# A graph and attention kernel: VectorE writes the row numbers of the indirect gathers, and the ring of gathered rows grows from two blocks to four

## The chip, the core and the metric

The kernel runs on one core of a Trainium2 chip. The metric is the device time of one execution in microseconds; lower is better. The core has five engines that run their own instruction streams and meet only at semaphores: TensorE (PE, with its weight loads shown apart as PEld), VectorE (DVE), ScalarE (ACT), GpSimd (POOL) and SyncE (SP, which here only issues DMAs). Indirect DMAs, in which the rows to be read are named by a list of numbers in on-chip memory, are issued by GpSimd.

## The reference, cut to what matters

`x` has 6250 nodes of 256 features. Three parts follow each other; the first two start from the same layer norm:

```python
xn = _layernorm(x, axis=-1)
# graph sum: for every edge (both directions, 412,500 in all) a row of h_nbr is added to its target
h_self, h_nbr = xn @ W0.T + b0, xn @ W1.T + b1
agg = segment_sum(h_nbr[src], dst)          # gathers 256-float rows
y   = relu(batchnorm(h_self + agg))
# four transformer layers with linear attention on xn (256 wide, feed-forward 1024)
x = x + y + mix(xn)
# mixture of four experts, whose scores come from a graph attention over 131,072 edges
x = x + experts(layernorm(x), gat_scores(edge_index))   # gathers 24-float rows
```

What the change touches is the gathering: rows of `h_nbr` for the graph sum, and rows of a small table `tab` for the graph attention.

## The kernel before, in words

The edges are first sorted on the chip into chunks of 128 edges whose targets lie in one tile of 128 nodes. Four chunks make a **block** (`UB = 4`); the graph sum has `GNN_BLOCKS` = 904 blocks, the graph attention 294.

One block of the graph sum goes through four engines, all in the class `Gathers`. GpSimd (`gather`, L606 to L611) waits until a slot of the ring is free, copies the block's 4 columns of row numbers out of `src_list` into `numbers` (L608), drains its pipeline (L609) and issues four indirect DMAs (L611), each of which brings 128 rows of 1 KB. VectorE (`stage`, L602) builds four 128x128 one-hot matrices from the target numbers. TensorE (`add_up`, L620) multiplies one-hot by rows, four products into PSUM. VectorE (`accumulate`, L627) adds the four products to tiles of `Y`, whose numbers it loads into registers (`chunk_tiles`, L143). The ring has two slots of four chunks: `gather` of block q waits for `summed` >= q + 1, and `summed` begins at 2 and counts TensorE's blocks, so it is block q - 2 that must be done.

The 904 blocks do not have a phase of their own. 896 of them are spread over the four transformer layers (`mix_phase`), beside work that has nothing to do with them; 8 are left for `sum_phase`. A layer has four stages, each over 48 full tiles of 128 nodes and a last, smaller one: stage 0 (projection to q, k, v, its results stored to DRAM), stage 1 (context of k and v, loaded back), stage 2 (attention output, q loaded back) and stage 3 (feed-forward). Stages 0 to 2 carry one block a tile; stage 3 carries ten blocks in six tiles (`BESIDE`), 80 in all. The loops of stage 0 have bodies of two tiles (`tiles_from_first`, `tiles_to_last`), those of stages 1 and 2 of four (`tiles4`; GpSimd's of two), those of stage 3 of six (`tiles_by_six`). Within a tile the order of instructions on each engine is fixed by hand: on VectorE the stage's own work, then `stage` of block q + 1, then `accumulate` of block q, except in stage 2, where `stage` comes first.

The first pass of the graph attention (`expert_phase`, L1425 to L1504) works in the same way on its own ring of two blocks. GpSimd waits for `diag_ready` and `rest_diag_ready` of block q - 2, copies the numbers (L1440), drains and issues four indirect DMAs of 128 rows of 96 bytes (L1443). VectorE waits for the four gathers, copies the rows away (L1481), builds two of the four diagonal matrices (L1483) and, in `largest`, reduces the products of the block before (L1490, L1493). ScalarE builds one-hot and the other two diagonals (L1404, L1406, L1469), TensorE multiplies (L1455).

Of the kernel before, what the change touches and what calls it, by code (L numbers as in the profile page):

```python
# [38 lines left out]
UB = 4  # L39
GNN_E, GAT_E = 206250, 131072  # L40
# [11 lines left out]
BESIDE = ((0, 1), (2, 3), (4,), (5, 6), (7, 8), (9,))  # L52
SIX = len(BESIDE)
WITH_SIX = sum(len(x) for x in BESIDE)
WITH_LAYER = 3 * (T - 1) + WITH_SIX * (T - 1) // SIX
# [527 lines left out]
class Gathers:  # L583

    def __init__(self, nc, e, kind, width, rows_d, src_list, node_list, tile_d, blocks, own):  # L590
        self.nc, self.e, self.width, self.rows_d, self.blocks = nc, e, width, rows_d, blocks
        self.src_list, self.node_list, self.tile_d = src_list, node_list, tile_d
        self.numbers = e.sb(kind + "_numbers", [P, 2 * UB], i32, own)
        self.onehot = e.sb(kind + "_onehot", [P, 2 * UB, P], f32, own)
        self.rows = e.sb(kind + "_rows", [P, 2 * UB, width], f32, own)
        self.tile_row = e.sb(kind + "_tile_row", [1, blocks * UB], i16, own)
        self.staged, self.summed = e.sem(kind + "_staged"), e.sem(kind + "_summed")
        self.gathered = [e.sem(f"{kind}_gathered{i}") for i in range(2 * UB)]

    def stage(self, q, b):  # L600
        for s in range(UB):
            last = self.nc.vector.tensor_scalar(self.onehot[:, UB * b + s, :], self.e.node_no[:, :],  # L602
                                                self.node_list[:, bass.ds(q * UB + s, 1)], None, ALU.is_equal)
# [11 lines left out]
    def add_up(self, pe, q, b, j, psG):  # L615

        pe.wait_ge(self.staged, q + 1)
        for i in range(UB * b, UB * b + UB):
            pe.wait_ge(self.gathered[i], j * 16 + 16)
            last = self.nc.tensor.matmul(psG[:, i, :], self.onehot[:, i, :], self.rows[:, i, :], start=True, stop=True)  # L620
# [10 lines left out]
def mix_phase(nc, A, e):  # L631
# [23 lines left out]
    with nc.Block() as block:  # L655
# [6 lines left out]
        def _(v):  # L662
# [4 lines left out]
            v.sem_inc(G.summed, 2)  # L667
            G.stage(0, 0)
            e.all_stats(v)
# [12 lines left out]
    def tiles_from_first(eng, step):  # L682

        step(0, 0, P, FIRST)
        step(1, 1, P, 0)
        with eng.Fori(1, (T - 1) // 2) as j:
            for b in range(2):
                step(j * 2 + b, b, P, j)
        step(T - 1, 0, LAST, EVEN - 1)

    def tiles_to_last(eng, step, first):

        with eng.Fori(first, (T - 1) // 2 - 1) as j:
            for b in range(2):
                step(j * 2 + b, b, P, j)
        step(T - 3, 0, P, (T - 1) // 2 - 1)
        step(T - 2, 1, P, (T - 1) // 2 - 1)
        step(T - 1, 0, LAST, EVEN - 1)

    def tiles_by_six(eng, step, to_last=False):  # L700

        with eng.Fori(0, (T - 1) // SIX - to_last) as j:
            for b in range(SIX):
                step(j * SIX + b, b, P, j)
        if to_last:
            for b in range(SIX):
                step(T - 1 - SIX + b, b, P, (T - 1) // SIX - 1)
        step(T - 1, 0, LAST, (T - 1) // SIX)
# [8 lines left out]
    def block_j(l, p, j):  # L717
        return l * (WITH_LAYER // 2) + (j + p * (T - 1) // 2)

    def beside(l, b, j):  # L720

        return [(l * WITH_LAYER + (j * WITH_SIX + (3 * (T - 1) + i)), i % 2,
                 l * (WITH_LAYER // 2) + (j * (WITH_SIX // 2) + (3 * (T - 1) + i) // 2)) for i in BESIDE[b]]

# [4 lines left out]
    def gathers(pool, l, p):  # L729
# [3 lines left out]
        tiles(pool, step)  # L733

    with nc.Fori(0, LAYERS) as l:
# [24 lines left out]
        with ExitStack() as own:  # L760
# [10 lines left out]
            with nc.Block() as block:  # L771
# [5 lines left out]
                def _(v):  # L777
# [3 lines left out]
                    def step(t, b, n, j):  # L781
# [1073 lines left out]
```

## Time and profile before

| what | us |
|---|---|
| median of 3 runs | 15425.31 |
| lowest and highest | 15409.89, 15428.27 |
| span of the profiled execution | 15460.3 |
| POOL busy | 4834.8 (31%) |
| DVE busy | 9064.3 (59%) |
| PE busy | 11253.5 (73%) |

The profiled execution has no other time of its own than its span, 15460.3 us from first to last instruction; that is 35 us above the median of the runs. The page divides the span into 40 slices of 386 us: the transformer layers lie in slices 10 to 28, the first pass of the graph attention in slices 29 to 35. In the views below an engine's idle time stands in square brackets ahead of an instruction, with what ended it; "issue" means that the profile shows no other engine that it waited for. Drains, register operations and semaphore waits are not busy time. A row of busy time by stretch gives the stretch (start:end and length in us), the busy time of PE, PEld, DVE, ACT and POOL with the number of instructions in parentheses, the granted share of TensorE's clock, the busy share of the DMA engines and the GB/s that they moved.

### The profile page before, as it was taken

What the parts mean: (1) busy time and instruction counts of PE and PEld (TensorE: products, weight loads), DVE (VectorE), ACT (ScalarE), POOL (GpSimd) and SP (SyncE); (2) the same over time, 40 slices, a digit from 0 to 9 for tenths busy, and PEclk for the clock granted to TensorE, in tenths of its full rate; (3) what the DMA queues carried; (4) which work ended last, traced back from release to release, by engine and by line L of the source; (5) the groups of instructions that cost most, each with busy time, mean ns of one, the idle gap of its engine ahead of it and who ended that gap; (6) DMA issues with size and microseconds to landing.
All of it is one profiled execution on the core that took longest, in us unless ns stands there. A gap on an engine that the chain in (4) does not pass through costs nothing. (4 is left out here: it accounts for less than half of the span.)

```text
span 15460.3 us, 230158 instructions
## 1 busy us (share of the span) xinstructions
PE 11253.5 (73%) x45932; PEld 7209.3 (47%) x45933; DVE 9064.3 (59%) x28884; ACT 6013.0 (39%) x15907; POOL 4834.8 (31%) x6006
## 2 busy tenths in 40 slices
PE   5666666655767877678767877678656666699989
PEld 3333233323434754357433664347422222289989
DVE  6999999987545455454544445454445555544432
ACT  2665556654200321013200232003246666666633
POOL 0000000001554545455455545555235555500000
PEclk8888888988856997589866999579768888855599
DMA  1000000001333233322433233332200000100000
GB/s 36 1 1 2 1 1 1 1 2 30 116 95 77 70 91 111 87 76 69 107 106 85 70 75 116 99 77 70 52 9 7 7 7 7 7 1 0 0 20 9
DMA packets 473744, 694.65 MB, mean 45 GB/s; under 512 B 120949, under 2 KB 355765, under 8 KB 473527
## 3 DMA queue, kind: packets, MB, share of 16 engines
q0 software_dynamic: 211200, 488.71, 13.2%
q1 hardware_dynamic: 262326, 204.02, 4.2%
q14 instruction: 202, 1.65, 0.0%
q8 instruction: 16, 0.26, 0.0%
HBM read 601.84 MB, written 90.50 MB: 45 GB/s over the span
## 5 line engine op out<-in xcount | busy, mean ns | idle before, releaser
L611 POOL DMA_INDIRECT gnn_rows<-hn_d,gnn_numbers x3616 | 3458.3, 956 | 3309.5 <-issue 3304.9
L620 PE MATMUL psG<-gnn_rows,gnn_onehot 128*128 128x256 f32 x7232 | 2987.7, 524 | 1523.1 <-DMA gnn_rows<-hn_d,gnn_numbers 1425.8
L627 DVE TENSOR_TENSOR Y<-Y,psG 128x256 f32 x3616 | 1524.0, 421 | 2564.1 <-PE psG L620 2014.4
L620 PEld LDWEIGHTS psG<-gnn_rows,gnn_onehot 128*128 128x128 f32 x7232 | 1416.3, 235 | 2957.2 <-DMA gnn_rows<-hn_d,gnn_numbers 2329.7
L1455 PE MATMUL psM<-gat_diag,gat_onehot 128*128 128x512 f32 x2352 | 1378.0, 741 | 815.8 <-ACT gat_diag L1469 815.7
L572 PE MATMUL psL<-gnn_R,gnn_L 128*128 128x452 f16 x6448 | 1306.3, 357 | 337.2 <-ACT gnn_L L559 304.3
L1443 POOL DMA_INDIRECT gat_rows<-tab_d,gat_numbers x1176 | 1123.7, 955 | 986.9 <-issue 986.9
L608 POOL COPY gnn_numbers<-gnn_src 128x4 int32 x904 | 192.3, 213 | 3904.4 <-issue 3592.6
L1455 PEld LDWEIGHTS psM<-gat_diag,gat_onehot 128*128 128x128 f32 x2352 | 532.8, 238 | 1660.3 <-DVE gat_diag L1483 950.8
L1469 ACT ACTIVATE gat_diag<-ident,nil,gat_rows 128x128 f32<-128x128 f32 x2352 | 937.8, 480 | 654.9 <-DMA gat_rows<-tab_d,gat_numbers 654.5
L535 DVE TENSOR_SCALAR gnn_R<-chunk_no,chunk_of 128x452 f16<-128x452 f16 x3224 | 1099.0, 416 | 0.0
L572 PEld LDWEIGHTS psL<-gnn_R,gnn_L 128*128 128x128 f16 x6448 | 608.5, 98 | 1037.8 <-issue 384.1
L602 DVE TENSOR_SCALAR gnn_onehot<-node_no,gnn_node 128x128 f32<-128x128 f32 x3616 | 818.1, 297 | 172.1 <-issue 164.3
L554 ACT ACTIVATE gnn_off<-lane,minus_lane 128x128 f16<-128x128 f16 x1432 | 452.2, 386 | 1052.3 <-PEq L565 1052.3
L1126 PEld LDWEIGHTS psU<-HT,W 128*128 128x128 f32 x6272 | 759.6, 198 | 12.7
L1126 PE MATMUL psU<-HT,W 128*128 128x128 f32 x6272 | 757.5, 281 | 0.0
L1106 ACT ACTIVATE GT<-psU,b 128x128 f32<-128x128 f32 x1568 | 448.2, 368 | 784.8 <-PE psU L1126 784.8
L1136 PE MATMUL psF<-W,GT 128*128 128x256 f32 x3136 | 719.3, 383 | 0.0
L559 ACT ACTIVATE gnn_L<-gnn_off,pay_hi,minus_hi 128x128 f16<-128x128 f16 x1432 | 690.0, 482 | 64.7 <-issue 63.0
L533 DVE TENSOR_SCALAR gnn_L<-lane,lane_of,pay_hi 128x128 f16<-128x128 f16 x1792 | 704.2, 393 | 6.6 <-PEq L565 6.6
L534 DVE TENSOR_SCALAR gnn_L<-lane,lane_of,pay_lo 128x128 f16<-128x128 f16 x1792 | 703.7, 393 | 0.0
L197 ACT ACT_TABLE_LOAD x9 | 11.5, 1283 | 1768.3 <-PEq L1005 1601.2
(290 smaller groups left out, 18307.2 us busy)
## 6 DMA issues: line engine op xcount, KB each, us to landing
gnn_rows<-hn_d,gnn_numbers POOLq DMA_INDIRECT x3616, 2.8
k_d<-KV SPq DMA_DIRECT2D x196, 128.0 KB
v_d<-KV SPq DMA_DIRECT2D x196, 128.0 KB
q_d<-QT SPq DMA_DIRECT2D x196, 128.0 KB, 1.8
KIN<-k_d SPq DMA_DIRECT2D x196, 128.0 KB, 2.3
VIN<-v_d SPq DMA_DIRECT2D x196, 128.0 KB, 2.9
QIN<-q_d SPq DMA_DIRECT2D x196, 128.0 KB, 2.3
gat_rows<-tab_d,gat_numbers POOLq DMA_INDIRECT x1176, 2.4
```

What stands on the lines that cost most here:

```text
L533: V.tensor_scalar(L[:, b + k, 0, :], w.lane[:, :], w.lane_of[:, at], w.pay_hi[:, at], ALU.is_equal, ALU.mult)
L535: last = V.tensor_scalar(R[:, b + k, :], w.chunk_no[:, 0:Q], w.chunk_of[:, at], None, ALU.is_equal)
L572: last = nc.tensor.matmul(w.psL[:, h, 0:Q], L[:, b + k, h, :], R[:, b + k, :], start=False, stop=False)
L602: last = self.nc.vector.tensor_scalar(self.onehot[:, UB * b + s, :], self.e.node_no[:, :], self.node_list[:, bass.ds(q * UB + s, 1)], None ...
L611: self.nc.gpsimd.indirect_dma_start(out=self.rows[:, i, :], out_offset=None, in_=self.rows_d, in_offset=bass.IndirectOffsetOnAxis(ap=self. ...
L620: last = self.nc.tensor.matmul(psG[:, i, :], self.onehot[:, i, :], self.rows[:, i, :], start=True, stop=True)
L627: self.nc.vector.tensor_tensor(Y[:, t, :], Y[:, t, :], psG[:, UB * b + s, :], ALU.add)
L1126: last = nc.tensor.matmul(psU[:, m, :], W1[:, c, m * P:(m + 1) * P], HT[:, b % 2, c * P:(c + 1) * P], start=(c == 0), stop=(c == HALF - 1))
L1136: last = nc.tensor.matmul(psF[:, 0:D], GT[:, m, :], W2[:, m, :], start=(m == 0), stop=(m == MF - 1))
L1443: nc.gpsimd.indirect_dma_start(out=rows[:, b, s, :], out_offset=None, in_=e.tab_d, in_offset=bass.IndirectOffsetOnAxis(ap=numbers[:, b, s: ...
L1455: last = nc.tensor.matmul(psM[:, b, s, :], oh[:, b, s, :], diag[:, b, s, :, :].rearrange("p h n -> p (h n)"), start=True, stop=True)
L1469: last = S.activation(diag[:, b, s, h, :], ident[:, :], ACT.Identity, bias=nil[:, :], scale=rows[:, b, s, HE + GH + h:HE + GH + h + 1])
```

## The change

Three things. First, the copy of the row numbers goes from GpSimd to VectorE: a new `number(q, r)` does it, called in `accumulate` of block q for block q + 4 right after the wait for `summed`, and counted by a new semaphore `numbered`. GpSimd's `gather` then only waits for `numbered` and for `summed` and issues its four DMAs: its copy and its drain are gone. Second, rows and numbers have `RING = 4` slots of four chunks (the one-hots and PSUM stay at two); `summed` begins at 4, so `gather` of block q waits for TensorE's block q - 4. Third, since slots are static in the code, loop bodies grow to a multiple of four blocks: four tiles instead of two in stage 0, twelve instead of six in stage 3; GpSimd's loops go from two tiles to four; the 8 blocks of `sum_phase` are unrolled. In the graph attention the ring stays at two blocks; VectorE writes the numbers of block q + 2 in `spread` of block q, and the copy and drain of GpSimd go there too. Its gather semaphores are those of the graph sum, counted on from where they stand.

```diff
+RING = 4
-BESIDE = ((0, 1), (2, 3), (4,), (5, 6), (7, 8), (9,))
+BESIDE = ((0, 1), (2, 3), (4,), (5, 6), (7, 8), (9,), (10, 11), (12, 13), (14,), (15, 16), (17, 18), (19,))
 class Gathers:
-        self.numbers = e.sb(kind + "_numbers", [P, 2 * UB], i32, own)
+        self.numbers = e.sb(kind + "_numbers", [P, RING * UB], i32, own)
-        self.rows = e.sb(kind + "_rows", [P, 2 * UB, width], f32, own)
+        self.rows = e.sb(kind + "_rows", [P, RING * UB, width], f32, own)
+    def number(self, q, r):
+
+        self.nc.vector.tensor_copy(self.numbers[:, UB * r:UB * r + UB], self.src_list[:, bass.ds(q * UB, UB)]).then_inc(self.numbered, 1)
+
-    def gather(self, pool, q, b):
+    def gather(self, pool, q, r):
+        self.e.hold(pool, self.numbered, q + 1)
         self.e.hold(pool, self.summed, q + 1)
-        self.nc.gpsimd.tensor_copy(self.numbers[:, UB * b:UB * b + UB], self.src_list[:, bass.ds(q * UB, UB)])
-        pool.drain()
-        for i in range(UB * b, UB * b + UB):
+        for i in range(UB * r, UB * r + UB):
             self.nc.gpsimd.indirect_dma_start(
                 out=self.rows[:, i, :], out_offset=None, in_=self.rows_d,
                 in_offset=bass.IndirectOffsetOnAxis(ap=self.numbers[:, i:i + 1], axis=0)).then_inc(self.gathered[i], 16)
-    def accumulate(self, v, q, b, psG, Y):
+    def accumulate(self, v, q, r, psG, Y, more=True):
         tiles = self.e.chunk_tiles(v, self.tile_row, q)
-        self.e.hold(v, self.summed, q + 3)
+        self.e.hold(v, self.summed, q + (RING + 1))
+        if more:
+            self.number(q + RING, r)
         for s, t in enumerate(tiles):
-            self.nc.vector.tensor_tensor(Y[:, t, :], Y[:, t, :], psG[:, UB * b + s, :], ALU.add)
+            self.nc.vector.tensor_tensor(Y[:, t, :], Y[:, t, :], psG[:, UB * (r % 2) + s, :], ALU.add)
             v.drain()
...
-            v.sem_inc(G.summed, 2)
+            v.sem_inc(G.summed, RING)
             G.stage(0, 0)
+            for r in range(RING):
+                G.number(r, r)
...
-    def tiles_by_six(eng, step, to_last=False):
+    def tiles_by_dozen(eng, step, to_last=False):

-        with eng.Fori(0, (T - 1) // SIX - to_last) as j:
-            for b in range(SIX):
-                step(j * SIX + b, b, P, j)
+        with eng.Fori(0, (T - 1) // DOZEN - to_last) as j:
+            for b in range(DOZEN):
+                step(j * DOZEN + b, b, P, j)
...
                     def step(q, b, j, more):
+                        hold(pool, numbered, q + 1)
                         hold(pool, diag_ready, q + 1)
                         hold(pool, rest_diag_ready, q + 1)
-                        nc.gpsimd.tensor_copy(numbers[:, b, :], e.gat_src[:, bass.ds(q * UB, UB)])
-                        pool.drain()
...
-                    def spread(q, b, j):
+                    def number(q, b):
+                        V.tensor_copy(numbers[:, b, :], e.gat_src[:, bass.ds(q * UB, UB)]).then_inc(numbered, 1)
+
+                    def spread(q, b, j, more):
                         for s in range(UB):
-                            hold(v, gathered[b * UB + s], j * 16 + 16)
+                            hold(v, gathered[b * UB + s], j * 16 + (already + 16))
+                        if more:
+                            number(q + 2, b)
                         V.tensor_copy(rows_all[:, bass.ds(q * UB, UB), :], rows[:, b, :, 0:MSG])
```

## Rows read from the trace of the kernel before

**Rows 1.** The page: span, and GpSimd's gathers (busy, mean ns | idle before).
```profile
span 15460.3 us, 230158 instructions
L611 POOL DMA_INDIRECT gnn_rows<-hn_d,gnn_numbers x3616 | 3458.3, 956 | 3309.5 <-issue 3304.9
```

**Rows 2.** Busy time by stretch: layer 0, layer 3 (stages 0, 2, 3), graph attention.
```profile
3789.00:4160.00 371.00, 292.65 (x954) 165.31 (x954) 233.98 (x708) 96.66 (x240) 197.32 (x240) 0.94 0.39 117
4176.00:4536.00 360.00, 255.05 (x572) 143.86 (x572) 139.54 (x429) 20.41 (x49) 192.44 (x240) 0.56 0.36 105
4547.00:4933.00 386.00, 272.23 (x572) 143.94 (x572) 196.42 (x617) 0.00 (x0) 193.99 (x240) 0.65 0.36 82
4945.00:5562.00 617.00, 533.79 (x2985) 447.19 (x2986) 293.77 (x912) 207.82 (x520) 321.14 (x400) 0.96 0.27 68
...
9210.00:9595.00 385.00, 293.17 (x954) 166.39 (x954) 234.22 (x709) 96.65 (x240) 196.96 (x240) 0.93 0.42 113
...
9983.00:10358.00 375.00, 262.12 (x572) 140.36 (x572) 195.82 (x617) 0.00 (x0) 194.43 (x240) 0.68 0.33 84
10371.00:10972.00 601.00, 526.44 (x2990) 444.53 (x2990) 294.46 (x916) 208.63 (x522) 321.28 (x400) 0.97 0.24 70
...
11370.00:13560.00 2190.00, 1378.01 (x2352) 532.77 (x2352) 1271.84 (x2355) 1494.78 (x3823) 1181.11 (x1470) 0.84 0.10 7
```

**Rows 3.** Timeline of GpSimd, one block in stage 1 (start, us, instruction, idle before).
```profile
4303.27 0.19 POOL L608 COPY gnn_numbers<-gnn_src 128x4 int32 x1
4306.05 0.97 POOL L611 DMA_INDIRECT gnn_rows<-hn_d,gnn_numbers  x1 [2.60 <-issue]
4307.32 0.95 POOL L611 DMA_INDIRECT gnn_rows<-hn_d,gnn_numbers  x1 [0.30 <-issue]
```

**Rows 4.** Timeline of GpSimd: first block of stage 1, a block of the graph attention.
```profile
4177.41 0.97 POOL L611 DMA_INDIRECT gnn_rows<-hn_d,gnn_numbers  x1 [0.79 <-issue]
...
12406.48 0.97 POOL L1443 DMA_INDIRECT gat_rows<-tab_d,gat_numbers  x1 [2.23 <-issue]
```

**Rows 5.** Landing times of line L611; then stage 2 at 4606 us, TensorE and GpSimd.
```profile
DMA to landing us min/median/max: 2.6/2.8/6.5
...
4606.26 0.67 PE L620 MATMUL psG<-gnn_rows,gnn_onehot 128*128 128x256 f32 x2 [1.73 <-DMA gnn_rows<-hn_d,gnn_numbers]
...
4611.77 1.22 PE L620 MATMUL psG<-gnn_rows,gnn_onehot 128*128 128x256 f32 x2 [0.30 <-DMA gnn_rows<-hn_d,gnn_numbers]
...
4612.66 0.97 POOL L611 DMA_INDIRECT gnn_rows<-hn_d,gnn_numbers  x1 [5.14 <-issue]
```

**Rows 6.** VectorE's waits in 3850:4155, 4240:4530, 4720:4928, 11420:13500 (total us, times, longest).
```profile
DVE Y L627 <- PE psG L620: 64.2, 39, 2.6
...
DVE Y L627 <- PE psG L620: 143.4, 38, 4.3
...
DVE Y L627 <- PE psG L620: 48.8, 27, 2.4
...
DVE rows_all L1481 <- DMA gat_rows<-tab_d,gat_numbers: 666.3, 282, 3.6
```

**Rows 7.** Stage 3, one pass of the six-tile loop; timeline, then its busy time.
```profile
8732.22 0.42 DVE L1074 TENSOR_TENSOR X<-X,out_bias 128x256 f32 x1 [3.36 <-issue]
...
8734.81 0.88 DVE L602 TENSOR_SCALAR gnn_onehot<-node_no,gnn_node 128x128 f32<-128x128 f32 x4 [2.16 <-issue]
...
8740.85 0.42 DVE L627 TENSOR_TENSOR Y<-Y,psG 128x256 f32 x1 [0.88 <-issue]
...
8728.80:8804.30 75.50, 65.70 (x381) 56.36 (x380) 37.32 (x117) 26.20 (x67) 40.05 (x50) 0.98 0.24 70
```

**Rows 8.** Line L153, VectorE's small copies (duration ns min/median/max); TensorE in stage 1.
```profile
L153 DVE COPY MV<-bag x392: 169/170/331, 4552.7 to 10990.1; 128x2 f32 x180, 128x2 f32<-128x2 f32 x16
...
4298.65 1.07 PE L969 MATMUL psC<-VIN,KE 128*128 128x129 f32 x4
4301.33 5.05 PE L620 MATMUL psG<-gnn_rows,gnn_onehot 128*128 128x256 f32 x8 [1.61 <-DMA gnn_rows<-hn_d,gnn_numbers]
```

More of the change, by code:

```diff
@@ L732, in step @@
                 G.gather(pool, block_q(l, p, t), b)
-        tiles(pool, step)
+        e.tiles4(pool, step)
     with nc.Fori(0, LAYERS) as l:
@@ L1061, in step @@
                         if n == P:
-                            for q, parity, _ in beside(l, b, j):
-                                G.gather(pool, q, parity)
-                    tiles_by_six(pool, step)
+                            for q, r, _ in beside(l, b, j):
+                                G.gather(pool, q, r)
+                    tiles_by_dozen(pool, step)
                 @block.vector
@@ L1075, in step @@
                         if n == P:
-                            for q, parity, _ in beside(l, b, j):
-                                G.stage(q + 1, 1 - parity)
-                                G.accumulate(v, q, parity, psG, Y)
+                            for q, r, _ in beside(l, b, j):
+                                G.stage(q + 1, (r + 1) % RING)
+                                G.accumulate(v, q, r, psG, Y)
                         else:
@@ L1121, in step @@
                         blocks = beside(l, b, j) if n == P else []
-                        for q, parity, earlier in blocks[:1]:
-                            G.add_up(pe, q, parity, earlier, psG)
+                        for q, r, earlier in blocks[:1]:
+                            G.add_up(pe, q, r, earlier, psG)
                         for m in range(MF):
@@ L1129, in step @@
                                 last.then_inc(up_ready, 1)
[L1130 to L1131 removed]
+                        for q, r, earlier in blocks[1:]:
+                            G.add_up(pe, q, r, earlier, psG)
                         pe.wait_ge(down_added, l * (T + 1) + (t + 1))
@@ L1150, in sum_phase @@
     left = GNN_BLOCKS - MIXED
-    assert left % 2 == 0 and left > 2 and MIXED % 2 == 0 and (T - 1) % SIX == 0 and SIX % 2 == 0 and WITH_SIX % 2 == 0
+    assert MIXED % RING == 0 and left > RING and WITH_DOZEN % RING == 0 and (T - 1) % DOZEN == 0 and WITH_LAYER % RING == 0
     with nc.Block() as block:
-        def blocks(eng, step):
-            with eng.Fori(0, left // 2 - 1) as j:
-                for b in range(2):
-                    step(j * 2 + (MIXED + b), b, j + MIXED // 2, True)
-            for b in range(2):
-                step(GNN_BLOCKS - 2 + b, b, GNN_BLOCKS // 2 - 1, b == 0)
         @block.gpsimd
         def _(pool):
-            blocks(pool, lambda q, b, j, more: G.gather(pool, q, b))
+            for q in range(MIXED, GNN_BLOCKS):
+                G.gather(pool, q, q % RING)
         @block.tensor
         def _(pe):
-            blocks(pe, lambda q, b, j, more: G.add_up(pe, q, b, j, psG))
+            for q in range(MIXED, GNN_BLOCKS):
+                G.add_up(pe, q, q % RING, q // RING, psG)
         @block.vector
         def _(v):
-            def step(q, b, j, more):
-                if more:
-                    G.stage(q + 1, 1 - b)
-                G.accumulate(v, q, b, psG, Y)
-            blocks(v, step)
+            for q in range(MIXED, GNN_BLOCKS):
+                if q + 1 < GNN_BLOCKS:
+                    G.stage(q + 1, (q + 1) % RING)
+                G.accumulate(v, q, q % RING, psG, Y, q + RING < GNN_BLOCKS)
     with ExitStack() as own:
@@ L1496, in step @@
                     def step(q, b, j, more):
-                        spread(q, b, j)
+                        spread(q, b, j, more > 1)
                         largest(q - 1, 1 - b)
+                    number(0, 0)
+                    number(1, 1)
                     v.sem_inc(diag_ready, 2)
```

117 lines of the change are left out of this document (62 added, 55 removed).

## The prediction, made before the changed kernel was run

> **What bounds the kernel now.** I read the page first: GpSimd's 3616 gathers of the graph sum are busy for 3458 us, and ahead of them the engine is idle for 3310 us more, put down to "issue" [rows 1]. An engine that is 31% busy is usually no bound; an idle time as long as the work, with no other engine named, is worth a look. So the timeline of GpSimd came next [rows 3]: a copy of 0.19 us, 2.60 us of nothing, then a DMA every 1.27 or 1.25 us (0.95 busy, 0.30 between), and the next copy follows the fourth DMA without a gap (GpSimd's waits for a slot show no time of their own). Sum: 0.19 + 2.6 + 4 x 1.25 - 0.3 = 7.5 us a block, and the stretch of stage 1 is 360 us for 48 blocks, 7.5 each [rows 2]. In all 896 blocks beside the layers the copy follows the fourth DMA like this (the first of each stage apart), the first block at 3789 us, the last at 10964; so the wait for a free slot never binds, and GpSimd sets the pace of every stage. By the stretches, taking layers 0 and 3 together, a block costs 7.88, 7.50, 7.93 and 7.61 us in stages 0 to 3 [rows 2]. The graph attention does the same: 2.23 us ahead of the first DMA [rows 4], 2080 us for 282 blocks, 7.38 each [rows 6].
>
> What are the 2.6 us? Between copy and DMA stands only the drain. A stage's first block has nothing in flight, and its idle time is 0.79 us [rows 4]. Where the last gather of a block lands late, the idle time grows with it: at 4611.77 TensorE gets the fourth gather, at 4612.66 GpSimd goes on, after 5.14 us [rows 5]. So the drain waits until the DMAs issued before it have landed, 2.8 us from issue in the median [rows 5], and while it stands in the code no ring hides that, however deep.
>
> **What goes.** Copy, drain and restart leave GpSimd: 0.19 + 2.6 - 0.3 = 2.5 us a block. Two semaphore waits a block come in, but the sequencer runs ahead of the engine (the copy comes at once behind the fourth DMA, its wait for a slot being done by then), so I cost them at nothing as long as they are satisfied: cover is the 0.95 us of a DMA, and without it about 0.1 us a block. Queued behind an unsatisfied one are only further gathers. GpSimd then needs 4 x 1.25 = 5.0 us a block. Every stage falls to whatever is next.
>
> **What comes.** VectorE gets 1198 copies of 128x4 numbers, each between its wait for TensorE (or for the gathers) and its additions. The nearest row is its copy of 128x2 numbers, 0.17 us in the median and 0.33 at most [rows 8]; with some register work I take 0.27, bounds 0.17 and 0.5.
>
> **Stage 0, VectorE next.** In 305 us (39.5 blocks, 7.72 each) VectorE waited 64.2 us for TensorE's products, 1.63 a block [rows 6]. Not all goes away: where nothing is waited for, the loading of tile numbers leaves 0.88 us in that place [rows 7], and at least the 0.17 between any two instructions. 7.72 - 1.63 + 0.17 to 0.88 is 6.3 to 7.0; here the load starts early, under the one-hots, so I take 6.5, with the copy 6.8 (6.4 to 7.3). TensorE is 293 us busy in 371 [rows 2], 6.1 a block with its products stretched by waits, so below that. 192 x (7.88 - 6.8) = 207 us.
>
> **Stage 1, GpSimd still.** VectorE waited 143.4 us in 290 (38.75 blocks), 3.7 of 7.48; less that, plus 0.88, plus the copy: 4.9. TensorE runs here at a granted clock of 0.56, 1.2 GHz for most of the time [rows 2], and shows 5.05 us for the eight products, spread by landings, and 1.07 for its own [rows 8]; the products alone lie between that and some 3.8, so 4.9 to 6.1. GpSimd needs 5.0. I take 5.15 (5.0 to 5.6): 192 x (7.50 - 5.15) = 451 us.
>
> **Stage 2, VectorE next.** It waited 48.8 us in 208 (27.5 blocks), 1.77 of 7.56 [rows 6]. Here the load of tile numbers comes after the statistics with nothing above it, so a little more than 0.88 stays; I take 1.2: 7.0, with the copy 7.25 (6.7 to 7.5). 192 x (7.93 - 7.25) = 130 us.
>
> **Stage 3, TensorE next.** One pass of the six-tile loop takes 75.5 us for ten blocks, of which TensorE is busy for 65.7 at a clock of 0.98 [rows 7]. VectorE stalls behind the loop's branch, 3.36 us and then 2.16 more ahead of the one-hots [rows 7], with nothing named that it waits for; I take it to be fetching instructions. Passes of twelve tiles pay that half as often. 65.7, some 1.5 for hand-overs and a part of half the stall give 68.5 a pass, 6.85 a block (6.6 to 7.4): 320 x (7.61 - 6.85) = 243 us. VectorE's own time, with ten copies more, I put near 60 a pass.
>
> **Graph attention, VectorE next.** It waited 666.3 us for gathers in 282 blocks, 2.36 of 7.38 [rows 6]. Four semaphore waits and the branch stay there; with about 1.0 for them VectorE needs 6.0, with the copy 6.25 (5.9 to 6.6). ScalarE is 1495 us busy in 294 blocks, 5.1 each [rows 2], and GpSimd 5.0. The ring stays two deep, but block q + 2 may be asked for some 2.4 us into VectorE's block q and lands 4 x 1.25 + 2.8 later, at 10.2, before VectorE gets to it at 12.5. 294 x (7.38 - 6.25) = 332 us.
>
> **Late landings.** 75 of the 904 blocks show over 3.5 us ahead of their first DMA, about ten at the end of each sorted group; in the row shown the gathers land every (4611.77 - 4606.26) / 3 = 1.84 us [rows 5]. That is a floor of 7.35 us a block which no ring lifts: some 0.4 above the stage's own, minus 25 us in all.
>
> **Stage starts.** The first DMA of a stage no longer waits for copy and drain, 1 us, 16 times: 16 us. The unrolled last eight blocks I leave out.
>
> **The sum.** 207 + 451 + 130 + 243 + 332 + 16 - 25 = 1354 us. The profiled execution's span is 15460.3 [rows 1], so 14106 of it; the runs' median is 0.23% lower, which makes 14070 us.
>
> **Rivals.** First, longer loops cost fetches. The loop whose branch stalls has 117 of VectorE's busy instructions in a pass [rows 7]; the four-tile loop of stage 2, where I see no such gap, has 617 / 49 x 4 = 50, and stage 0's goes from half of 708 / 49 x 4 = 58 to the whole, and 4 copies [rows 2]. If that one stalls too, it is 5.5 us in 10 passes of 4 layers, 220 us; if stage 3's doubled body stalls twice as long, its saving goes, 45; if TensorE's loop (twice 381 + 380 [rows 7]) has a stall like it, 12 passes, 66. Together 14400 us. For it: the stall exists. Against: 62 is nearer to 50 than to 117. Chance 0.14. The Trainium skill, "Runtime: NRT & Kernel Launch", section "Instruction fetch mechanics", says that most engines hold 512 instructions, TensorE 2048, in a window of two pages, and that a taken branch out of the window has to fetch. By it TensorE and stage 0 would be spared and this rival would shrink to the 45 us, 14115; that a branch can stall agrees with the row, how long a loop may be no row here shows.
>
> Second, VectorE's copy collides with GpSimd. A gather's issue covers 0.95 of every 1.25 us; a copy that had to sit out the one it meets would wait 0.76 x 0.95 / 2 = 0.36 us, in the 678 blocks where VectorE binds 245 us: 14315 us. The row of small copies speaks against it: none of 392 took over 0.33 us although GpSimd was busy with DMAs for half of the layers. Chance 0.04. The Trainium skill, "SBUF — State Buffer", section "SBUF: two separate sides", states it as an exclusive lock: whichever of VectorE's copy and GpSimd's instruction comes first holds the shared ports for its whole length. By that rule 14315, by the row nothing; the row decides.
>
> Third, the change doesn't do what it says: the 2.6 us belong to any hand-over and come back with the two new waits. Then only the copy goes, 1198 x 0.19 = 228 us: 15200 us. Against it: the idle time follows the landings, and is 0.79 without them. Chance 0.05.
>
> Fourth, and slower: without drains up to sixteen gathers are outstanding, and the DMA side serves all of them as slowly as the late ones, or more so beside the stages' loads. It is one number, the time per gather: at 1.84 us the layers stay about where they are; the point from which the kernel loses is where 896 x (4s - 7.71) eats the 332 us of the graph attention, s = 2.02; at 2.2 it would be 16080 us. For it: late spells, and 1.5 times the traffic. Against: within a block four gathers follow each other at 1.25 us and still land after 2.8 us in the median. Chance 0.04.
>
> **How the numbers follow.** Forecast 0.73, rivals 0.14, 0.04, 0.05 and 0.04. The lower bounds of the unknown costs together take some 220 us off (13850), the upper ones with part of the first rival add some 430 (14500): the range, with the third and fourth rivals left out. What differs by 0.2% can't be told from no change here; only the fourth rival ends slower, so faster 0.95, within 0.2% 0.01, slower 0.04.
>
> **What would show it.** GpSimd's timeline in stage 1 with DMAs every 1.25 us across block borders, and 5.0 to 5.2 us a block; in stages 0 and 2 VectorE's wait for TensorE's products gone and GpSimd idle for want of numbers; in stage 3 TensorE busy for nearly the whole pass. I am wrong if an idle time of 2 us or more stands ahead of every fourth DMA in stage 1, if gathers land at over 1.5 us apart outside the late spells, or if VectorE shows gaps behind the branch of stage 0.

## The result, and the profile of the changed kernel

The changed kernel takes 13812 us in the median (13800 to 13814), against 15427 (15410 to 15429) before it on the same chip: a ratio of 0.8953, 95% interval 0.894 to 0.8965. That is 38 us below the low end of the range, and 258 below the forecast. The profiled execution's span went from 15460.3 to 13812.4 us, 1648 us less, where the sum had 1354.

The page first: span, GpSimd's gathers and VectorE's new copies (busy, mean ns | idle before).

```profile
span 13812.4 us, 228469 instructions
L611 POOL DMA_INDIRECT gnn_rows<-hn_d,gnn_numbers x3616 | 3475.6, 961 | 6147.2 <-issue 5033.3
L605 DVE COPY gnn_numbers<-gnn_src 128x4 int32 (+1 forms) x904 | 166.9, 185 | 930.0 <-issue 475.5
```

The idle time ahead of the gathers is longer than in [rows 1] only because it holds the long wait before the very first gather, 3598.3 us, which had stood ahead of a copy before (GpSimd's waits from 3795 to 9820 us: total, times, longest):

```profile
POOL gnn_rows L611 <- issue: 5033.3, 2956, 3598.3
```

Without that wait 2549 us are left, against 3309.5 before; they are the 0.30 between two DMAs and GpSimd's waits for others. GpSimd's timeline in stage 1, which answers [rows 3] (two blocks touch between the last two lines):

```profile
4303.84 0.95 POOL L611 DMA_INDIRECT gnn_rows<-hn_d,gnn_numbers  x1 [0.30 <-issue]
4305.10 0.95 POOL L611 DMA_INDIRECT gnn_rows<-hn_d,gnn_numbers  x1 [0.30 <-issue]
4306.35 0.95 POOL L611 DMA_INDIRECT gnn_rows<-hn_d,gnn_numbers  x1 [0.31 <-DVE gnn_numbers L605]
```

A DMA every 1.25 us straight across the border; copy and 2.60 us are gone. The stretches of layer 0 (stages 0 to 3) and of the graph attention, with the columns of [rows 2]: start and end, their difference, busy time of TensorE, its weight loads, VectorE, ScalarE and GpSimd, then granted clock, DMA share, GB/s:

```profile
3795.00:4115.00 320.00, 246.66 (x943) 157.99 (x942) 238.08 (x744) 102.57 (x237) 185.69 (x192) 0.99 0.47 136
4135.00:4381.00 246.00, 172.25 (x581) 108.65 (x582) 146.23 (x478) 20.41 (x49) 183.66 (x192) 0.85 0.54 155
4392.00:4730.00 338.00, 210.08 (x580) 151.42 (x580) 205.71 (x665) 0.00 (x0) 186.34 (x192) 0.75 0.43 94
4741.00:5255.00 514.00, 498.11 (x3031) 447.69 (x3032) 305.70 (x1005) 210.61 (x530) 305.45 (x320) 0.99 0.35 82
...
10130.00:11910.00 1780.00, 1223.91 (x2349) 472.58 (x2350) 1310.02 (x2644) 1493.82 (x3822) 1186.40 (x1177) 0.92 0.11 9
```

VectorE's waits in stage 0 (3860 to 4080, two lines), stage 1 (4150 to 4370), stage 2 (4560 to 4700, two lines) and the graph attention (10300 to 11800), as in [rows 6]:

```profile
DVE gnn_numbers L605 <- issue: 24.8, 32, 0.9
...
DVE QM L813 <- issue: 4.6, 8, 0.6
...
DVE gnn_numbers L605 <- PE psG L620: 49.3, 41, 2.3
...
DVE gnn_numbers L605 <- issue: 15.4, 14, 1.2
DVE gnn_numbers L605 <- PE psG L620: 6.7, 6, 1.2
...
DVE gat_numbers L1485 <- issue: 213.6, 248, 1.0
```

In stage 0 and the graph attention VectorE hardly waits for another engine any more (in the graph attention 2.4 us of 1500, for gathers): what stands ahead of its copy is "issue", its own register loads and semaphore instructions. It is the bound there, and nearly so in stage 2. In stage 1 it still waits for products, 1.2 us each time: GpSimd is the bound.

By the timelines, from the first gather of a stage to the first of the next, four layers together, with the mean distance of VectorE's blocks:

| | before, us | changed, us | less by | forecast | changed, us a block | forecast |
|---|---|---|---|---|---|---|
| stage 0 | 1573 | 1390 | 183 | 207 | 6.89 | 6.8 |
| stage 1 | 1487 | 1026 | 461 | 451 | 5.01 | 5.15 |
| stage 2 | 1569 | 1400 | 169 | 130 | 7.06 | 7.25 |
| stage 3 | 2571 | 2169 | 402 | 243 | 6.37 | 6.85 |
| last 8 blocks | 69 | 40 | 29 | left out | 5.0 | |
| graph attention | 2168 | 1763 | 405 | 332 | 5.99 | 6.25 |

All else moved by under 6 us. More than half of what the sum lacks stands in stage 3.

### The profile page after: what moved, and what is told of

The parts are those of the page before. It is cut to its first block and busy times, and to the rows that moved or that the text cites. A ratio compares the mean times of both kernels' runs of the same rounds, so it can differ in the third digit from the quotient of the medians.

```text
span 13812.4 us, 228469 instructions
## 1 busy us (share of the span) xinstructions
PE 10216.2 (74%) x45932; PEld 7009.7 (51%) x45933; DVE 9236.1 (67%) x30082; ACT 6027.4 (44%) x15907; POOL 4665.1 (34%) x4808
## 5 line engine op out<-in xcount | busy, mean ns | idle before, releaser
L611 POOL DMA_INDIRECT gnn_rows<-hn_d,gnn_numbers x3616 | 3475.6, 961 | 6147.2 <-issue 5033.3
L620 PE MATMUL psG<-gnn_rows,gnn_onehot 128*128 128x256 f32 x7232 | 2232.7, 447 | 837.4 <-DVE gnn_onehot L599 478.6
L620 PEld LDWEIGHTS psG<-gnn_rows,gnn_onehot 128*128 128x128 f32 x7232 | 1465.6, 218 | 1479.3 <-DMA gnn_rows<-hn_d,gnn_numbers 601.0
L1461 PE MATMUL psM<-gat_diag,gat_onehot 128*128 128x512 f32 x2352 | 1225.4, 669 | 560.6 <-DVE gat_diag L1494 534.0
L1449 POOL DMA_INDIRECT gat_rows<-tab_d,gat_numbers x1176 | 1186.0, 1009 | 585.7 <-issue 335.0
L1461 PEld LDWEIGHTS psM<-gat_diag,gat_onehot 128*128 128x128 f32 x2352 | 473.0, 211 | 1312.3 <-DVE gat_diag L1494 773.5
L536 DVE TENSOR_SCALAR gnn_R<-chunk_no,chunk_of 128x452 f16<-128x452 f16 x3224 | 951.9, 334 | 0.0
L605 DVE COPY gnn_numbers<-gnn_src 128x4 int32 (+1 forms) x904 | 166.9, 185 | 930.0 <-issue 475.5
L560 ACT ACTIVATE gnn_L<-gnn_off,pay_lo,minus_lo 128x128 f16<-128x128 f16 x1432 | 684.8, 478 | 0.0
L1501 DVE TENSOR_REDUCE gat_most<-psM 128x16 f32<-128x2048 f32 x294 | 671.5, 2284 | 3.2 <-PE psM L1461 3.2
```

Of the source, the lines that this page charges most:

```text
L536: last = V.tensor_scalar(R[:, b + k, :], w.chunk_no[:, 0:Q], w.chunk_of[:, at], None, ALU.is_equal)
L560: last = nc.scalar.activation(L[:, b + k, h, :], off[:, b + k, :], ACT.Relu, bias=what[:, at], scale=minus[:, at])
L611: self.nc.gpsimd.indirect_dma_start(out=self.rows[:, i, :], out_offset=None, in_=self.rows_d, in_offset=bass.IndirectOffsetOnAxis(ap=self. ...
L620: last = self.nc.tensor.matmul(psG[:, UB * (r % 2) + s, :], self.onehot[:, UB * (r % 2) + s, :], self.rows[:, UB * r + s, :], start=True, ...
L1449: nc.gpsimd.indirect_dma_start(out=rows[:, b, s, :], out_offset=None, in_=e.tab_d, in_offset=bass.IndirectOffsetOnAxis(ap=numbers[:, b, s: ...
L1461: last = nc.tensor.matmul(psM[:, b, s, :], oh[:, b, s, :], diag[:, b, s, :, :].rearrange("p h n -> p (h n)"), start=True, stop=True)
```

## The experiments

All times are medians in us. The ratios are to the kernel before, run beside it on the same chip. It took 15463 us beside the first four runs, and 15417 to 15420 beside the others; so between the first four and the rest, 0.3% (some 40 us) is the chip, and the ratios are what to compare. The sums by stage are worked out as above, each from one execution.

| run | time | ratio (95%) | stages 0, 1, 2, 3 | graph attention |
|---|---|---|---|---|
| drain put back | 15485 (one run) | | 1575, 1487, 1560, 2572 | 2204 |
| own semaphore | 13854 | 0.8962 (0.8947 to 0.8977) | 1347, 1172, 1367, 2156 | 1748 |
| ring of two | 13826 | 0.8942 (0.8927 to 0.8957) | 1393, 1028, 1402, 2159 | 1784 |
| ring of two, twelve tiles | 13853 | 0.8961 (0.8946 to 0.8975) | 1393, 1025, 1404, 2179 | 1787 |
| changed, again | 13809 | 0.8958 (0.8943 to 0.8973) | 1389, 1023, 1404, 2164 | 1761 |
| drain alone replaced | 13977 | 0.9065 (0.905 to 0.908) | 1351, 1170, 1371, 2269 | 1748 |
| two copies | 13855 | 0.8984 (0.8969 to 0.8999) | 1399, 1023, 1406, 2174 | 1791 |
| half down projection | 13768 (one run) | | 1389, 1023, 1404, 2132 | 1761 |
| shifted by 42 | 13847 | 0.898 (0.8965 to 0.8995) | 1371, 1168, 1367, 2128 | 1752 |
| shifted by 106 | 13951 | 0.9045 (0.9029 to 0.906) | 1349, 1168, 1368, 2234 | 1773 |
| each its own | 13578 | 0.8803 (0.8789 to 0.8818) | 1425, 1029, 1251, 2128 | 1685 |
| each its own, stage 0 back | 13535 | 0.8775 (0.876 to 0.879) | 1380, 1027, 1251, 2131 | 1681 |

**The drain put back.** One line in the changed kernel, and the same in the graph attention:

```diff
         self.e.hold(pool, self.summed, q + 1)
+        pool.drain()
         for i in range(UB * r, UB * r + UB):
```

> The changed kernel with one instruction more on GpSimd: a drain between the waits of a block and its four indirect DMAs, in the mixing layers and in the graph attention. VectorE still writes the numbers, ring and loops stay as changed. Theory 1 (what bound the kernel before was GpSimd's drain, which waits until the four gathers issued before it have landed): every block pays again the 2.6 us or so that stood ahead of its first DMA, less only the copy's own 0.17 us, so stages 1 and the graph attention go back to 7.1 to 7.5 us a block, and the time to 15,150 to 15,450 us. Rival (the copy on GpSimd between the transfers was what cost, or the shorter ring and loops): the time stays within 100 us of 13,812.

15485 us, where the kernel before takes 15463: all of the gain is gone, though VectorE writes the numbers and the ring is four deep. GpSimd's timeline in stage 1:

```profile
4305.38 1.01 POOL L612 DMA_INDIRECT gnn_rows<-hn_d,gnn_numbers  x1 [0.30 <-issue]
4309.16 0.95 POOL L612 DMA_INDIRECT gnn_rows<-hn_d,gnn_numbers  x1 [2.76 <-issue]
```

With nothing to drain but DMAs, GpSimd idles for 2.76 us, as long as copy and idle time together before (0.19 + 2.60) [rows 3]: the landing sets the moment, and the copy had been hidden in that wait. The expectation had taken 0.17 off for it, and the time is 35 us above its upper end, about what this chip is slower by.

**The copy on GpSimd with a semaphore of its own.** Ring and loops as changed:

```diff
-        self.e.hold(pool, self.numbered, q + 1)
         self.e.hold(pool, self.summed, q + 1)
+        self.nc.gpsimd.tensor_copy(self.numbers[...], self.src_list[...]).then_inc(self.numbered, 1)
+        self.e.hold(pool, self.numbered, q + 1)
```

> The changed kernel, but GpSimd copies the numbers again and, in place of the drain, waits for a semaphore that its own copy raises; ring and loops stay as changed. Theory 1 (the drain waited for the landings, not for the copy): the copy and its hand-over cost 0.5 to 1.0 us of GpSimd a block, which only stage 1 pays (192 blocks, 96 to 192 us more), while VectorE, which sets stages 0 and 2 and the graph attention, is rid of its copy (0.15 to 0.25 us in 678 blocks, 100 to 170 us less): 13,750 to 13,900 us, with 5.5 to 6.0 us a block in stage 1. Rival (any hand-over from GpSimd's copy to its DMAs behind other DMAs costs about 2.6 us): 7.4 us a block in stage 1 and in the graph attention, 15,000 us or more.

13854 us, stage 1 at 5.79 a block. Copy and hand-over behind four DMAs, the last of them 0.94 us old:

```profile
4254.73 0.20 POOL L605 COPY gnn_numbers<-gnn_src 128x4 int32 x1
4255.75 0.97 POOL L608 DMA_INDIRECT gnn_rows<-hn_d,gnn_numbers  x1 [0.81 <-POOL gnn_numbers L605]
```

0.81 us, where the drain took 2.60 [rows 3]: the drain waited for the landings, not for the copy. Against the changed kernel (the run "changed, again") stage 1 pays 149 us, and the stages in which VectorE is rid of its copy give back 42, 37, 8 and 13; by the ratios, 0.8962 and 0.8958, there is no difference that counts.

**Only the drain replaced, all else as before.** The same edit in the kernel before, in both loops:

```diff
-        self.nc.gpsimd.tensor_copy(self.numbers[...], self.src_list[...])
-        pool.drain()
+        self.nc.gpsimd.tensor_copy(self.numbers[...], self.src_list[...]).then_inc(self.numbered, 1)
+        self.e.hold(pool, self.numbered, q + 1)
```

> The kernel before with one thing changed: GpSimd still copies the numbers, but in place of the drain it waits for a semaphore that its own copy raises; ring of two, short loops, nothing on VectorE. Theory 1 (the drain's wait for landings was the whole loss): as fast as the changed kernel within 60 us, 13,790 to 13,880 us, with 5.7 to 5.9 us a block in stage 1, since the copy stays on GpSimd, and VectorE without its copy a little faster in stages 0 and 2. Rival (the ring of four, the numbers by VectorE or the longer loops carry part of the gain): 14,000 us or more. Left open by the ring of two: whether VectorE's 5.4 us of stall at the branch of stage 3, which that run showed as 0.4 us, come back with this code.

13977 us: 1440 of the 1607 us, but 97 more than the upper end expected, neither the theory's number nor the rival's. Stages 0 to 2 and the graph attention are those of the run before; stage 3 takes 2269, 105 us more than in the changed kernel. The stall is back, as in [rows 7], with a second gap of 2.1 to 2.8 us ahead of the one-hots behind it:

```profile
4901.23 0.42 DVE L1074 TENSOR_TENSOR X<-X,out_bias 128x256 f32 x1 [3.11 <-issue]
```

**The ring of two with numbers by VectorE**, first with the loops of before, then with stage 3's loop over twelve tiles.

```diff
+    def number(self, q, b):
+        self.nc.vector.tensor_copy(self.numbers[...], self.src_list[...]).then_inc(self.numbered, 1)
     def gather(self, pool, q, b):
+        self.e.hold(pool, self.numbered, q + 1)
         self.e.hold(pool, self.summed, q + 1)
-        self.nc.gpsimd.tensor_copy(...); pool.drain()
     def accumulate(...):
         self.e.hold(v, self.summed, q + 3)
+        if more:
+            self.number(q + 2, b)
```

> The kernel before, but VectorE writes the numbers (two blocks ahead, the ring as deep as before) and GpSimd neither copies nor drains; the loops are as before (two, four and six tiles). Theory 1 (the drain alone was the bound; two blocks are enough to cover the landing, since four DMAs take 5.0 us to issue and land 1.8 to 2.8 us later): stage 1 at 5.0 to 5.3 us a block, stage 3 slower than in the changed kernel by the stalls of its shorter loop (six a layer instead of two, 3 to 5.5 us each: 50 to 90 us), late spells less well hidden (0 to 60 us): 13,850 to 13,980 us. Rival (the four deep ring is needed, because with two a block's DMAs wait for the products of the block two before): 6 us or more a block in stage 1, 14,300 us or more.

> As the ring of two with numbers by VectorE, but stage 3 loops over twelve tiles as in the changed kernel. Theory 1: stage 3 gets its shorter time back (50 to 90 us less than with six tiles), and what is left between this and the changed kernel (0 to 60 us) is the ring and stage 0's loop: 13,800 to 13,890 us. Rival (the loop length costs or gives nothing, the ring gives stage 3 its time): the same as with six tiles within 20 us.

13826 and 13853 us. With twelve tiles and a ring of two the ratio is that of the changed kernel in either of its runs, and stage 1 takes 5.03 us a block: two blocks are enough, and the ring of four is worth nothing here. With six tiles the time lies 24 us below the range expected, and on the loops both expectations were off: six tiles are not slower than twelve but 20 us faster in stage 3, since the stall, which had been there with six tiles before, is missing:

```profile
4941.93 0.17 DVE L153 COPY MV<-bag 128x2 f32 x1 [0.16 <-issue]
4942.44 0.43 DVE L1080 TENSOR_TENSOR X<-X,out_bias 128x256 f32 x1 [0.35 <-issue]
```

This loop is longer than that of before (350 instructions of VectorE against 330), so the stall can't come from a loop's length alone.

**The same loop, shifted.** To the kernel with only the drain replaced, memsets were added once, ahead of the first layer:

```diff
+            for i in range(42):
+                V.memset(scrap[:, i:i + 1], 0.0)
             G.stage(0, 0)
```

> The kernel in which only the drain is replaced (13,977 us), with 42 small memsets more on VectorE, once, before the first layer: the loop of stage 3 keeps its six tiles and its 330 instructions, but begins 42 instructions later in VectorE's program. In that kernel each pass of the loop ends with 5.0 to 5.6 us of stall behind VectorE's branch and with five fetches of instructions (packets of 8192 bytes, 128 instructions of 64 bytes), in the kernel with the ring of two and numbers by VectorE, whose loop is longer by 20 instructions, with none of either. Theory 2 (it is where the loop lies among the blocks of 128 instructions that decides: over three blocks it stays with the engine, over four it is fetched anew in each pass; by the two starts known, 42 more puts it on three): the stall and the fetches vanish, 24 passes are 4.5 to 5.4 us shorter each, and the time is 13,850 to 13,885 us. Rival (the stall belongs to what the loop does or to its length): 13,965 to 13,990 us with the stall as it is.

> As the run with 42 memsets, but with 106 of them, half a block of 128 instructions further on: by theory 2 the loop lies on four blocks again, so the 5.0 to 5.6 us of stall and the five fetches a pass are back: 13,970 to 14,000 us. Rival (memsets ahead of the loop do something else than shift it): the same time as with 42.

13847 and 13951 us, against 13977 unshifted. One pass (stretches as in [rows 7]) unshifted, by 42 and by 106:

```profile
4898.00:4965.70 67.70, 63.77 (x382) 57.08 (x381) 37.38 (x117) 26.35 (x67) 40.20 (x50) 0.97 0.26 76
...
4956.40:5018.80 62.40, 61.59 (x382) 55.72 (x381) 37.23 (x117) 26.24 (x67) 40.85 (x51) 1.00 0.31 88
...
4965.50:5032.30 66.80, 63.21 (x382) 56.89 (x381) 37.09 (x117) 26.30 (x67) 40.59 (x51) 0.97 0.29 83
```

and the queue of instruction fetches (packets, MB) in the same passes, unshifted and by 106; by 42 the view has no such line:

```profile
q14 instruction: 5, 0.04, 0.2%
...
q14 instruction: 5, 0.04, 0.3%
```

The stall is instruction fetch, and the place of the loop decides whether it is paid: with the same instructions, 42 memsets earlier in the program take 141 us from stage 3, and 64 more give 105 of them back. Other stretches moved too, with no edit of theirs: stage 0 takes 20 us more by 42 than unshifted or by 106, the graph attention 21 more by 106 than by 42. No run tells why, but a difference of some 20 us in the sum of one stage, between two kernels whose code differs ahead of it, can be place alone. Shifted by 106, the gap behind the branch is 3.1 us in the timeline and the second one is missing; why there is only one, no run tells. The time with 42 is 3 us below the expected, that with 106 19 below. The Trainium skill, "Runtime: NRT & Kernel Launch", section "Instruction fetch mechanics", has a window of two pages of 256 instructions, out of which a taken branch must fetch. The trace agrees that a loop well under 512 instructions can stall or not by its place, but the fetches it shows are of 8192 bytes, 128 instructions, half such a page, and pages of 256 don't fit the three runs: a loop of 330 that lies on three of them unshifted and on two after 42 more would still lie on two after 64 more, where the stall is back. Blocks of 128, as in the first of the two expectations, fit all three.

**Two copies on VectorE**, to price one:

```diff
         self.nc.vector.tensor_copy(self.numbers[...], self.src_list[...]).then_inc(self.numbered, 1)
+        self.nc.vector.tensor_copy(self.spare[...], self.src_list[...])
```

> The changed kernel with every copy of numbers on VectorE made twice, the second into a tile that nobody reads (mixing layers and graph attention). Theory 1 (VectorE sets stages 0 and 2 and the graph attention, GpSimd stage 1, TensorE stage 3): stages 0 and 2 and the graph attention, 678 blocks, grow by 0.1 to 0.25 us a block, 70 to 170 us in all; stages 1 and 3 stay within 0.05 us a block: 13,880 to 14,010 us. Rival (something else sets these stages and VectorE has slack in them): under 30 us more. Rival (VectorE's copies hold up GpSimd's DMAs): stage 1 above 5.15 us a block.

13855, beside 13809 for the changed kernel on the same chip: 46 us, below what the theory expected and above its first rival's 30. The graph attention pays 30, stages 0 and 3 some 10 each, stage 2 1, stage 1 nothing. The sums by stage hold only to some 20 us, since the added copies also shift all code behind them (place alone, above). The timeline in stage 2 shows why a second copy is cheap:

```profile
4607.35 0.17 DVE L606 COPY gnn_numbers<-gnn_src 128x4 int32 x1 [1.01 <-issue]
4607.43 0.16 DVE L607 COPY gnn_spare<-gnn_src 128x4 int32 x1
4607.51 0.42 DVE L632 TENSOR_TENSOR Y<-Y,psG 128x256 f32 x1
```

The three start 0.08 us apart; the second copy is worth less than its own 0.17. Taking the first copy away gave more, some 0.2 us a block in stages 0 and 2 (the own semaphore against the changed kernel), with a semaphore and an address of its own in it. That VectorE sets stage 0 and the graph attention rests on the waits above, and for stage 0 on these 0.2 us, more than on this run; for stage 2 this run doesn't show it.

**Half of the down projection**, to see what sets stage 3:

```diff
-   last = nc.tensor.matmul(psF[:, 0:D], GT[:, m, :], W2[:, m, :], start=(m == 0), stop=(m == MF - 1))
+   if m % 2 == 0:
+       last = nc.tensor.matmul(psF[:, 0:D], GT[:, m, :], W2[:, m, :], start=(m == 0), stop=(m == MF - 2))
```

> The changed kernel without half of the down projection in stage 3 (8 of the 16 matmuls of each tile, every second chunk of the hidden width, are left out). Theory 1 (TensorE sets stage 3): each tile is rid of 1.8 us of TensorE, until VectorE is next at about 10.7 us for a tile with two blocks and 6.3 for one with one (55.4 us for six tiles, against 63.6 now): 48 to 65 us less in each of the four layers, 13,550 to 13,630 us. Rival (VectorE or GpSimd already sets stage 3): under 20 us a layer less, 13,740 us or more.

13768 us: stage 3 loses 31 us in four layers, 8 in each: the rival's number. TensorE is rid of 1.8 us in each of 49 tiles, 88 us a layer, and gets 8 of them. TensorE, then VectorE in the same tile:

```profile
4888.27 1.89 PE L620 MATMUL psG<-gnn_rows,gnn_onehot 128*128 128x256 f32 x8
4890.00 1.89 PE L1149 MATMUL psF<-W,GT 128*128 128x256 f32 x8
4894.09 0.44 PE L205 MATMUL psT<-ident,XS 128*128 128x128 f32 x2 [2.20 <-DVE XS L201]
...
4890.42 0.40 DVE L605 COPY gnn_numbers<-gnn_src 128x4 int32 x1 [1.90 <-PE psG L620]
...
4893.42 0.61 DVE L201 TENSOR_SCALAR XS<-X,RS,NM 128x256 f32 x1 [0.31 <-issue]
```

The products of a tile's second block end at 4890.16; VectorE adds them up, then normalises the rows of the next tile but one, and TensorE's transposes wait for those: 3.9 us. The whole down projection (3.62 us) covers almost exactly this; half of it doesn't. So TensorE is busy in 498 of 514 us of stage 3 in the changed kernel, but a chain through VectorE about as long as its last step lies beside it.

Part of it came back as clock, too. The stretch of the products behind an idle time of 4.63 us of TensorE (waiting for the normalised rows):

```profile
4881.20:4884.80 3.60, 3.60 (x12) 2.89 (x11) 1.99 (x9) 0.81 (x2) 2.53 (x3) 0.53 0.38 109
```

A granted clock of 0.53 is 1.2 GHz for nearly all of it: eight matmuls in 3.54 us, 1.89 elsewhere.

**A version from what was learned.** From the kernel before, with no drain: GpSimd copies and waits for its own copy in stages 0, 2 and 3, VectorE copies in stage 1 and the graph attention; memsets shift stage 3's loop; and

```diff
 # stage 2 (and, in the first of the two, stage 0 ahead of the normalised rows)
                         V.tensor_tensor(X[:, t, :], X[:, t, :], out_bias[:, 0, :], ALU.add)
+                        if n == P:
+                            row = G.tiles_of(v, block_q(l, 2, t))
                         v.drain()
 # graph attention
-                        for s in range(UB):
-                            hold(v, gathered[b * UB + s], j * 16 + 16)
+                        hold(v, gathered[b], j * (16 * UB) + 16 * UB)
```

> A version put together from what the runs showed, from the kernel before: no drain; GpSimd copies the numbers and waits for its own copy where VectorE is the bound (stages 0, 2 and 3), VectorE copies them where GpSimd is (stage 1) and in the graph attention; in stages 0 and 2 the tile numbers of the sums are loaded beside earlier work of the tile, and in the graph attention one wait for all four gathers of a block takes the place of four; memsets shift stage 3's loop to a place where theory 2 has no stall. Theory 1 with theory 2: stage 1 at 5.0 us a block (150 us less than with the copy on GpSimd), stages 0 and 2 0.15 to 0.5 us a block below 6.65 and 6.87, the graph attention at 5.2 to 5.7: 13,320 to 13,620 us. Rival (these loads and waits are hidden already, and the graph attention is bound elsewhere): 13,700 us or more.

> The version put together, with the load of tile numbers in stage 0 back behind the one-hots, where it was. In the run before it, that load, put ahead of the normalised rows, left VectorE idle for 1.11 us a block there, against 0.77 us behind the one-hots, and stage 0 took 7.07 us a block against 6.68 with the load behind them. Theory (the load takes about 1.1 us wherever it stands and is hidden only beside what VectorE still has queued): stage 0 back at 6.65 to 6.8 us a block, 55 to 75 us less in all: 13,500 to 13,530 us. Rival (stage 0 got slower by something else of that version): 13,560 us or more.

13578, then 13535 us: 0.8775 of the kernel before and 2% below the changed one. Stage 2 went to 6.25 us a block and the graph attention to 5.73, above the 5.2 expected at best: ScalarE, too, waits for gathers there (101.7 us of 1400), and there is little slack left. Stage 0 got slower with its load moved and recovered with it back (1425 to 1380), though to 6.84 a block, a little above the 6.65 to 6.8 expected (with 52 memsets ahead; 42 alone had made it 6.79 instead of 6.68). The load of tile numbers stops VectorE for 0.7 to 1.1 us where nothing is queued above it; in stage 0 the moved load, then stage 2 behind its addition (the 0.31 that stood there included):

```profile
3905.57 0.41 DVE L201 TENSOR_SCALAR XS<-X,RS,NM 128x256 f32 x1 [1.11 <-issue]
...
4553.97 0.42 DVE L1066 TENSOR_TENSOR X<-X,psF 128x256 f32 x1 [0.72 <-issue]
```

In stage 2 it takes the place of 0.31 and saves the 1.0 behind the statistics; in stage 0 it had been partly under the one-hots.

## Where the prediction held, and the step that failed

**The cause** was right: the drain waits for the gathers in flight. Put back, it takes the whole gain; replaced by a semaphore, alone, it gives nine tenths of it. So the drain was the bound; that VectorE writes the numbers is worth 149 us in stage 1 and costs some 0.2 us a block in stages 0 and 2, and the ring of four is worth nothing. The second rival (VectorE's copy sits out GpSimd's issue, 0.36 us on top of its own time) doesn't show: the 904 copies took 185 ns in the mean, and a block rid of its copy gained 0.2 us in all. The third rival (any hand-over costs 2.6 us) is out by the 0.81 us of the own semaphore, the fourth by 5.0 us a block in stage 1, where DMAs move 155 GB/s instead of 105 [rows 2].

**Stage 1** at 5.01 us a block lies at the low end of its bounds, and TensorE is no hindrance: its clock there is 0.85, not 0.56.

**Stage 3 is the step that failed.** Measured 6.37, forecast 6.85, below its bounds of 6.6 to 7.4: 159 of the missing 294 us. Its sum was 65.7 us of TensorE's busy time, 1.5 for hand-overs and part of half the stall, 68.5. The 65.7 were taken as a floor, but they belonged to a pass in which TensorE waits for landings. Its waits for gathers in stage 3 of layer 0 (4946 to 5561 us before, 4741 to 5255 changed):

```profile
PE psG L620 <- DMA gnn_rows<-hn_d,gnn_numbers: 57.4, 87, 2.3
...
PE psG L620 <- DMA gnn_rows<-hn_d,gnn_numbers: 1.9, 1, 1.9
```

The same instructions without these waits and without the stall keep TensorE busy for 61.59 us (shifted by 42), at a clock of 1.00 instead of 0.98, and the pass takes 62.40, so the floor was 4.1 too high and the hand-overs are 0.8. The clock is at most 0.02 x 65.7 = 1.3 of the 4.1; that the rest is waiting inside what the profile counts as busy is argued, not shown. The third term was 68.5 - 65.7 - 1.5 = 1.3 for the stall. From 62.4 to the 63.7 measured there is 1.3, too, but by luck: about half of it is stall (0.6 a pass, the 20 us between six and twelve tiles with a ring of two, over 32 passes), and the rest comes with the copies on VectorE, which the sum had at nothing here. A pass with the copies and without the stall (ring of two, six tiles):

```profile
4942.00:5005.30 63.30, 61.88 (x382) 55.76 (x381) 38.27 (x127) 26.32 (x67) 38.20 (x40) 1.00 0.29 83
```

Nor does TensorE set the stage alone, as the prediction had it: without half the down projection it is rid of 88 us a layer, and the layer gets 8 of them. The forecast of 68.5 is close to the pass that keeps all of the stall, 67.70. In the changed kernel a pass of twelve takes

```profile
4874.90:5005.60 130.70, 125.55 (x762) 112.83 (x761) 76.36 (x253) 52.48 (x133) 76.43 (x80) 0.99 0.28 81
```

65.35 for six tiles, with one gap of 2.9 us in twelve (the second of [rows 7] has gone), and the last twelve, unrolled on VectorE, pay none. Of the 402 us of stage 3, 303 come with the drain alone (2571 to 2269); the rest, 100, fits the stall: eight gaps of 2.9 us instead of 24 of some 5.

**The graph attention**: 5.99 against 6.25, 73 us. The remainder of 1.0 for the four waits was 213.6 / 248 = 0.86, and the copy, at 0.27, was too dear: 0.05 to 0.10 by the two runs that price it there, differences of 13 and 30 us where place alone can make 21. **Stage 2**: 7.06 against 7.25, 39 us: the remainder of 1.2 was 15.4 / 14 = 1.1, the copy 0.2. **Stage 0**: 6.89 against 6.8, 24 us the other way, within its bounds.

**Late landings** were to cost 25 us and cost none: gathers now take longer to land in the worst case, by the view of line L611 that [rows 5] shows of before,

```profile
DMA to landing us min/median/max: 2.6/2.8/13.0
```

but GpSimd no longer waits for that. Ten of the late blocks (from 103 on, in stage 2 of layer 0) come every 7.1 us on VectorE, like the rest of that stage, where before they came every 10.0: the floor of 7.35 was none. Even the last eight blocks are issued every 5.0 us, and those, left out, gave 29.

**The first rival** (longer loops cost fetches) had the mechanism and not the place: behind the branches of stage 0's longer loop and of TensorE's doubled one no stall like that of stage 3 shows, and where it was known, in stage 3, it became rarer and shorter. VectorE does show a gap behind the branch of stage 0, which the prediction had named as a sign of being wrong: 0.6 us once in four tiles (the QM line above). But the loop of before had one of 0.5 us once in two tiles, so it got rarer, and the sign was badly chosen. **The range** missed by the failed step: with stage 3 bounded below by 6.2 instead of 6.6 a block, its low end would have been 320 x 0.4 = 128 us lower. It was also narrower than its own terms: the lower bounds, all at once, are 192 x 0.4 + 192 x 0.15 + 192 x 0.55 + 320 x 0.25 + 294 x 0.35 = 394 us below the forecast, not 220, and a low end of 13676 would have held the measured time.

## What to carry to other kernels

A drain on GpSimd behind its own indirect DMAs waited here until they had landed; where only a small result must be seen, wait for that result's own semaphore. Don't take an engine's busy time from a stage in which it waits as its floor, above all with a granted clock below 1. A stall behind a loop's branch with fetches in the instruction queue may be a matter of where the loop lies: shift it before it is reshaped, and distrust differences of a few tens of us between kernels whose code has moved.

## What the runs showed of the hardware that was not expected

- The same loop of VectorE, 330 instructions, ends each pass with some 5.4 us of stall and five fetches, or with 0.34 us and none, by its place in the program (shifted by 106, with 3.1 us and five fetches).
- GpSimd hands its own copy to its own DMAs in 0.81 us behind four gathers; the drain takes 2.76.
- A load of four tile numbers into registers leaves VectorE idle for 0.7 to 1.1 us; in the graph attention, behind 1.29 us of queued work, it shows no gap.
- Work taken from TensorE came back as waiting and as clock: 0.53 behind 4.63 us of idling.
